# Splitting the GpSimd variance sums and powers of four normalisations into halves of four tiles

**Trace summary.** The page is one execution under the profiler, slowest core; times in us unless marked ns, Lnnn a source line. Parts: engine busy times, 40 slices in busy tenths (PEclk is TensorE's granted clock), DMA queues, the critical chain, the costliest instruction groups (busy, mean ns, idle before and its releaser), DMA issues.

```text
span 744.9 us, 9327 instructions
## 1 busy us (share of the span) xinstructions
PE 649.2 (87%) x2952; PEld 457.5 (61%) x2952; DVE 519.6 (70%) x1533; ACT 395.9 (53%) x697; POOL 380.5 (51%) x373
## 2 busy tenths in 40 slices
PE   4666759997999889997999889997999999899996
PEld 2544446665675666665675666666675766566674
DVE  6995367649883888649883898649882887268552
ACT  2504634675547735675547735674447642564543
POOL 2714243466554764466554764466554543445453
PEclk9556958999999999999999999999999999899998
DMA  8200020000020003000020003000010002000100
GB/s 243 60 0 1 29 57 1 0 1 15 18 83 1 0 15 100 1 1 14 22 79 0 2 14 101 0 1 15 17 56 0 1 15 72 0 2 14 43 15 15
DMA packets 29649, 20.92 MB, mean 28 GB/s; under 512 B 2144, under 2 KB 27680, under 8 KB 29600
## 3 DMA queue, kind: packets, MB, share of 16 engines
q1 hardware_dynamic: 29600, 20.33, 8.7%
HBM read 11.93 MB, written 4.19 MB: 22 GB/s over the span
## 4 chain that ended last, share of the span: by engine, by line
PE 52%; DVE 23%; ACT 12%; POOL 7%; issue 4%; DMA 1%; SPq 0%; POOLq 0%; DVEq 0%; ACTq 0%
PE psR L407 7%; DVE un L885 5%; PE psA L290 4%; PE psA L292 3%; ACT u L584 3%; PE psA L291 3%; PE psB L290 3%; POOL hid_l L807 3%; PE psB L292 3%; PE psB L291 3%; PE psY L290 3%; DVE hid L1070 3%; PE psR L380 3%; PE psC L465 2%; PE psR L319 2%
## 5 line engine op out<-in xcount | busy, mean ns | idle before, releaser
L807 POOL TENSOR_TENSOR hid_l<-hid,hid_h 128x512 fp32r<-128x512 f32 x144 | 186.4, 1294 | 257.9 <-ACT hid_h L669 257.3
L1061 DVE TENSOR_TENSOR gu<-psB,g 128x512 f32<-128x512 f32 x128 | 87.8, 686 | 134.5 <-ACT g L662 120.2
L662 ACT ACTIVATE g<-psA 128x512 f32<-128x512 f32 x128 | 75.5, 590 | 101.2 <-PE psA L292 100.6
L669 ACT ACTIVATE hid_h<-hid 128x512 fp32r<-128x512 f32 x144 | 90.3, 627 | 67.1 <-DVE hid L1070 60.4
L1070 DVE TENSOR_TENSOR hid<-psC,gu 128x512 f32<-128x512 f32 x128 | 87.7, 685 | 7.7 <-PE psC L465 5.2
L290 PE MATMUL psY<-hid_h,w_h 128*128 128x512 f32 x144 | 64.1, 445 | 8.9 <-POOL hid_l L807 8.4
L465 PE MATMUL psC<-combT,sel 128*128 128x512 f32 x128 | 58.3, 455 | 13.1 <-DVE hid L1070 10.8
L407 PE MATMUL psR<-gf,f 128*128 128x512 f32 x128 | 63.8, 592 | 0.0
L290 PE MATMUL psA<-h_h,w_h 128*128 128x512 f32 x128 | 62.6, 489 | 0.4
L291 PE MATMUL psY<-hid_h,w_l 128*128 128x512 f32 x144 | 57.9, 402 | 0.0
L292 PE MATMUL psY<-hid_l,w_h 128*128 128x512 f32 x144 | 57.7, 400 | 0.0
(11 more groups left out here) (210 smaller groups left out, 1486.6 us busy)
## 6 DMA issues: line engine op xcount, KB each, us to landing
xa<-in_x SPq DMA_DIRECT2D x16, 256.0 KB, 3.3
xb<-in_x SPq DMA_DIRECT2D x16, 256.0 KB, 4.3
Xo<-X SPq DMA_DIRECT2D x8, 512.0 KB, 3.2
out<-o SPq DMA_DIRECT2D x16, 256.0 KB, 2.3
X<-in_w1T SPq DMA_DIRECT2D x1, 512.0 KB, 5.4
Xo<-in_w3T SPq DMA_DIRECT2D x1, 512.0 KB, 6.2
h2T<-in_w2T SPq DMA_DIRECT2D x1, 512.0 KB, 6.2
y<-in_sel SPq DMA_DIRECT2D x1, 512.0 KB, 6.0
```

Of the source, the lines that this page charges most:

```text
L662: act.activation(g[:, n % 2, :], psA[:, :], ACT.Silu).then_inc(silu_done, 1)
L669: act.activation(hid_h[rows, n % 3, :], hid[rows, n % 3, :], ACT.Copy).then_inc(hid_hi, 1)
L807: pool.tensor_tensor(hid_l[:, n % 3, :], hid[:, n % 3, :], hid_h[:, n % 3, :].bitcast(F32), ALU.subtract).then_inc(hid_lo, 1)
L1061: dve.tensor_tensor(gu[:, n % 2, :], psB[:, :], g[:, n % 2, :], ALU.mult).then_inc(gu_ready, 1)
```

**Starting point.**

| | before |
|---|---|
| time, median of 3 runs | 746.67 us (745.27 to 748.35) |
| the profiled execution: its time, its span | 746.72 us, 744.9 us |
| busy TensorE matmul / VectorE / ScalarE / GpSimd | 649.2 / 519.6 / 395.9 / 380.5 us |
| chain that ended last: TensorE, VectorE, ScalarE, GpSimd | 52%, 23%, 12%, 7% |
| mean granted TensorE clock, share of full | 0.936 |
| TensorE transposes (L319) idle, waiting for the scaled tiles of VectorE | 24.9 us, 16 times |
| VectorE's scaling (L885) idle, waiting for GpSimd's power | 4.2 us, 8 times |

**Computes.**

```python
h = _layernorm(x) * (1 + ca) + sa                 # "x"
x_norm = _layer_norm(h, ln1_w, ln1_b)             # "h", ahead of the attention
h2 = _layer_norm(h + attn, ln2_w, ln2_b)          # "x1", ahead of the MLP
x = x + ga * attention_block(h)
h = _layernorm(x) * (1 + cb) + sb                 # "X", ahead of the experts
x = x + gb * experts(h)
```

**Patch.** The two operations `var + eps` and the power are issued for tiles 0 to 3 and then for tiles 4 to 7. `bn_aggr` signals after four tiles and again after eight. VectorE's scaling of the first stream for "x1" and "X" waits for the first half's power alone; `-mean` and `shift` stay whole and are issued with and after the second half.

```diff
@@ -761,13 +761,16 @@
 
             def inv_std(name, s):
 
-                pool.wait_ge(mv_done[name], s + 1)
-                pool.tensor_tensor(ve[name][:, :], mv[name][:, :, 1], eps[:, :], ALU.add).then_inc(ve_done[name], 1)
-                pool.tensor_tensor(negm[name][:, :], mv[name][:, :, 0], minus[:, :], ALU.mult).then_inc(negm_done[name], 1)
-                pool.wait_ge(ve_done[name], s + 1)
-                pool.tensor_tensor(rstd[name][:, :], ve[name][:, :], expo[:, :], ALU.pow).then_inc(rstd_done[name], 1)
+                for q in range(2):
+                    own = slice(q * TILES, q * TILES + TILES)
+                    pool.wait_ge(mv_done[name], 2 * s + q + 1)
+                    pool.tensor_tensor(ve[name][:, own], mv[name][:, own, 1], eps[:, own], ALU.add).then_inc(ve_done[name], 1)
+                    if q == 1:
+                        pool.tensor_tensor(negm[name][:, :], mv[name][:, :, 0], minus[:, :], ALU.mult).then_inc(negm_done[name], 1)
+                    pool.wait_ge(ve_done[name], 2 * s + q + 1)
+                    pool.tensor_tensor(rstd[name][:, own], ve[name][:, own], expo[:, own], ALU.pow).then_inc(rstd_done[name], 1)
                 pool.wait_ge(negm_done[name], s + 1)
-                pool.wait_ge(rstd_done[name], s + 1)
+                pool.wait_ge(rstd_done[name], 2 * s + 2)
                 pool.tensor_tensor(shift[name][:, :], negm[name][:, :], rstd[name][:, :], ALU.mult).then_inc(shift_done[name], 1)
 
             def modrow(r, s, q):
@@ -877,7 +880,8 @@
                 dve.wait_ge(st_done[name], s + 1)
                 for k in range(8):
                     last = dve.bn_aggr(mv[name][:, k, :], stats[name][:, k, :])
-                last.then_inc(mv_done[name], 1)
+                    if k % TILES == TILES - 1:
+                        last.then_inc(mv_done[name], 1)
 
             def normalise(dst, src, name, q):
                 for t in range(TILES):
@@ -959,7 +963,7 @@
 
             def a_norm2(s):
 
-                dve.wait_ge(rstd_done["x1"], s + 1)
+                dve.wait_ge(rstd_done["x1"], 2 * s + 1)
                 normalise(un, x1, "x1", 0).then_inc(u2_ready, 1)
 
             def a_u2hi(s):
@@ -986,7 +990,7 @@
                     last.then_inc(st_done["X"], 1)
 
             def a_norm3(s):
-                dve.wait_ge(rstd_done["X"], s + 1)
+                dve.wait_ge(rstd_done["X"], 2 * s + 1)
                 normalise(un, X, "X", 0).then_inc(u3_ready, 1)
 
             def a_h2hi(s, q):
```

**After the run.** The edit hardly moved the run time (+0.22%).

The kernel takes 748.03 us after the change (median of 20 runs, 745.11 to 749.66) against 746.25 us before (20 runs, 743.9 to 748.35): 1.0022 times as long, with a 95% interval of 1.0013 to 1.0031. The profiled execution took 748.6 us, its span is 746.7 us, and its mean granted TensorE clock is 0.937 (0.936 before). Lines behind the changed functions carry numbers 3 or 4 higher than before: L885 is now L889, L807 is L810.

The account below looks back on a forecast made before the run. The prediction took TensorE's wait for the transposes of the scaled tiles, in "x1" and "X" of each step, as the bound. Its terms summed to 8 x 0.6 = +4.8 us, taken as 4: 750.5 us, range 744 to 756.

Parts of the forecast that it names:

- A half should take about 0.9 us: GpSimd's power in each normalisation: taken as mostly proportional to columns, so a half takes about 0.9 us against 1.64 whole.
- the sequence ends about 0.4 us later: GpSimd's serial chain: one more sum, start and wait make the second half, shift and next hid_l about 0.4 us later.
- In "x1" VectorE can start 0.3 us earlier at most: VectorE's scaling in "x1": it idles only 0.30 us beforehand, so it can start at most 0.3 us earlier.
- ScalarE will end 0.4 us later, and the transposes of both streams with it: +0.4 us a step: ScalarE's scaling in "x1": it waits for shift, ends 0.4 us later and delays both transposes, about +0.4 us a step.
- In "X" VectorE does not wait for the power at all, and a longer sequence holds its tiles a little longer: +0.1 us a step: VectorE's scaling in "X": its tiles appear held up while GpSimd works, and a longer sequence adds 0.1 us a step.
- hid_l comes later after three of the four sequences: another +0.1 us a step: TensorE's wait for hid_l, 8.4 us in all: hid_l comes 0.4 us later after three sequences, +0.1 us a step.
- The sum: 0.6 us a step, 4.8 in all, taken as 4: Whole kernel: 8 x 0.6 = +4.8 us, taken as 4 us because part will be absorbed.
- the factor 8: Whole kernel: the 0.6 us loss of a step was multiplied by 8, giving +4.8 us.
- The rival that the prediction named: VectorE's scaling in "X" escapes a 1.3 us hold per step, "x1" loses 0.3: about 739 us; over 0.5% faster, chance 0.15.

**Why the prediction had the longer sequence right and its cost wrong.**

**What decided the time.** The kernel has four normalisations: "x" and "h", whose tiles ScalarE alone scales, and "x1" and "X", where VectorE scales one stream and ScalarE the other. The change does two things, and they nearly cancel. Halving the operations makes each of GpSimd's four sequences 0.5 to 0.6 us longer (2.36 us before, 2.88 after in "x1"), since a power of four columns takes 1.01 us where one of eight takes 1.64; that alone, with VectorE waiting for both halves, brings the kernel to 1.0147 times its old time, about 11 us. Letting VectorE start on the first half gives most of it back: with the early release the kernel is at 1.0022 times, 1.6 us. In a steady step both pairs of normalisations lose alike: 84.2 us with halves for "x1" and "X" alone and 84.2 with halves for "x" and "h" alone, against 83.8 without and 84.6 with all. But only "x1" and "X" have a user of the early half, and with their halves alone the first two steps gain 1.8 us where five steady ones lose 2.2: that leaves the kernel at 1.0008 times (0.9998 to 1.0019), where halves of "x" and "h" alone leave it at 1.0033 (1.0019 to 1.0047).

**A half should take about 0.9 us, and the sequence ends about 0.4 us later.** Nearly right: 1.01 us, and 0.5 to 0.6 us. One column took 0.56 us (the median; the mean was 0.58), four 1.01, eight 1.64, so a power costs about 0.4 us and 0.155 us for every column. A control showed that this length by itself is dear: the old kernel with a spare power of one column in each sequence, 0.56 us of work that nobody reads, took 1.0162 times as long.

**In "x1" VectorE can start 0.3 us earlier at most; ScalarE will end 0.4 us later, and the transposes of both streams with it: +0.4 us a step.** ScalarE did end 0.5 us later, but the step lost only 0.17 us there. The chain of waits shows why. Before the change it ran from the power over VectorE's scaling and the transposes to u2T_h, ScalarE's copy of the transposed tiles, and the first GELU of the MLP, gf (start us, us, what):

```profile
301.30 1.27 POOL hid_l L807
302.90 1.60 POOL rstd_x L768
304.53 0.43 DVE un L885 x2
305.05 1.56 DVE un L885 x2
306.65 0.67 PE psR L319 x4
307.34 0.60 ACT u2T_h L627
...
311.82 0.69 ACT gf L633
```

After it, VectorE is out of the chain, which runs over the second half's power, shift and ScalarE:

```profile
299.44 1.27 POOL hid_l L810
300.95 1.01 POOL rstd_x L771
302.27 0.98 POOL rstd_x L771
303.62 1.65 ACT un L584 x4
305.27 0.48 ACT g L662
305.75 0.48 ACT u2T_h L627
306.25 1.28 ACT L607
307.54 1.26 ACT u L607 x2
308.81 1.28 ACT L633
310.11 0.69 ACT gf L633
```

From the start of hid_l to the first gf it was 10.52 us (301.30 to 311.82) and is 10.67 (299.44 to 310.11). ScalarE's four tiles come half a microsecond later, but the first stream has been transposed by the time they are done, so ScalarE goes on to u2T_h without the wait for TensorE that it had before. VectorE started only 0.4 us earlier, but ended 1.35 us earlier, counted from the start of hid_l (5.29 us before, 306.59 less 301.30; 3.94 after, 303.38 less 299.44), for a reason that the prediction saw only for "X": its four tiles no longer meet hid_l. Before, the third tile ran from 305.05 to 306.34, 1.29 us, beside hid_l from 304.90 to 306.26; after, none of the 32 of "x1" took over 0.37. The Trainium skill, SBUF — State Buffer, section "Who interferes with whom", describes such a stall: VectorE and GpSimd share a pair of ports, and in VectorE's two-port modes the second to issue waits for the whole instruction of the first; the 1.29 us beside hid_l agree.

**In "X" VectorE does not wait for the power at all, and a longer sequence holds its tiles a little longer: +0.1 us a step.** The size was near on the mean (0.19 us, plus nothing in the stretch before), the way was another. VectorE's four tiles got shorter, 3.16 to 2.06 us, since one of them is held instead of two. But GpSimd's sequence is 0.62 us longer, and ScalarE takes its tiles that much later (3.58 us behind the start of the hid_l ahead of the sequence before, 4.20 after) and is now the one that is late. Its copies h2T began 7.36 us after that hid_l before (333.57 to 340.93) and 7.33 after (332.28 to 339.61), though the transposes were ready 1.1 us sooner. VectorE, done early, sits idle for ScalarE's g, and TensorE's wait moves behind VectorE's next operations: before the transposes of "X" it was idle 2.28 us and is now 1.16, but for the product gu that stands behind q and k it was idle 0.98 us and is now 2.43. VectorE's idle time after the change, and TensorE's before and then after:

```profile
339.22 0.69 DVE L1065 TENSOR_TENSOR gu<-psB,g 128x512 f32<-128x512 f32 x1 [1.43 <-ACT g L662]
```

```profile
348.24 0.50 PE L290 MATMUL psB<-h_h,w_h 128*128 128x512 f32 x1 [0.98 <-DVE gu L1061]
```

```profile
347.45 0.50 PE L290 MATMUL psB<-h_h,w_h 128*128 128x512 f32 x1 [2.43 <-DVE gu L1065]
```

The work that moved forward also met GpSimd elsewhere. Groups of VectorE's operations for q and k (L920 before, L924 after), with busy us and mean ns of one behind the first bar, before and then after:

```profile
L920 DVE SCALAR_TENSOR_TENSOR kT<-u,rqk 64x512 f32<-64x512 f32 x16 | 17.9, 1120 | 0.5
...
L920 DVE SCALAR_TENSOR_TENSOR qT<-u,rqk 64x512 f32<-64x512 f32 x16 | 15.2, 951 | 0.3
```

```profile
L924 DVE SCALAR_TENSOR_TENSOR kT<-u,rqk 64x512 f32<-64x512 f32 x16 | 20.6, 1288 | 0.5
...
L924 DVE SCALAR_TENSOR_TENSOR qT<-u,rqk 64x512 f32<-64x512 f32 x16 | 20.2, 1260 | 0.3
```

They take 1,288 and 1,260 ns after the change, 1,120 and 951 before, with the same work: 7.7 us more in all. Of the 18.3 us by which the scalings got shorter (40.8 us busy before, 22.5 after) that much came back here as busy time. Whether it cost time is not shown: in one of the steps before the change q and k together took as long (6.04 us, 341.42 to 347.46) as in the same step after it (6.12, 340.55 to 346.67), and that step was one of the shorter ones.

**hid_l comes later after three of the four sequences: another +0.1 us a step.** Too small, and not the dearest path: TensorE's wait for hid_l grew from 8.4 to 10.6 us in all, 0.3 us a step, but shift holds ScalarE's scaling of "x" too, which the prediction put at nothing. "x" costs 0.41 us a step. Rows of GpSimd's last hid_l ahead of the sequence of "x" and of ScalarE's scaling of "x" behind it, from the timelines of the same step, before and then after:

```profile
326.90 1.29 POOL L807 TENSOR_TENSOR hid_l<-hid,hid_h 128x512 fp32r<-128x512 f32 x1 [4.29 <-ACT hid_h L669]
...
330.71 1.65 ACT L584 ACTIVATE u<-xa,shift_x,rstd_x 128x128 f32<-128x128 f32 x4
```

```profile
325.20 1.29 POOL L810 TENSOR_TENSOR hid_l<-hid,hid_h 128x512 fp32r<-128x512 f32 x1 [4.29 <-ACT hid_h L669]
...
329.42 1.65 ACT L584 ACTIVATE u<-xa,shift_x,rstd_x 128x128 f32<-128x128 f32 x4 [0.42 <-POOL shift_x L774]
```

From hid_l to ScalarE's scaling it was 3.81 us (326.90 to 330.71), without a wait for GpSimd; it is 4.22 (325.20 to 329.42), and ScalarE sits idle 0.42 us for shift. Before the change the sequence ended just in time, 0.24 us ahead of that scaling; the delay went straight through, and the chain of waits, which ran over TensorE's matmuls and ScalarE's g to that scaling before, runs over GpSimd's powers and shift after. "h" cost nothing: its shift comes 0.6 us later, and nothing of that is left by the next step.

**The sum: 0.6 us a step, 4.8 in all, taken as 4.** The steady step lost 0.8 us, a little more; that it is near is partly luck, since "x1" was put too high (0.4 for 0.17) and "x" was left out (0.41). The step that failed is the factor 8: the prediction took every step for a steady one. In the first two steps the early start is worth more than the length costs: 1.9 us were gained from the first k to the second step's MLP, where the sum has a loss of 1.2, and where the kernel without the early release lost 2.7 us (102.6 us before, 100.7 after, 105.3 without it). From there on the profiled executions lost 4.1 us in five steps and 0.7 in the rest, 4.8 us, so 2.9 remain; 1.1 us less in the setup, which the change does not touch, makes the 1.8 us by which they differ. The medians differ by 1.8 us too; how much of the setup's difference is in them is not shown. In step 0 no hid_l separates the sequence from the four large operations xg. GpSimd's first xg, VectorE's scaling of "x1" and ScalarE's u2T_h in that step, from the timelines before and then after:

```profile
68.14 1.36 POOL L792 TENSOR_TENSOR xg<-x,modr 128x512 f32<-128x512 f32 x1
...
67.77 3.15 DVE L885 TENSOR_SCALAR un<-x,mv_x,rstd_x 128x128 f32<-128x128 f32 x4 [0.86 <-POOL rstd_x L768]
...
71.66 0.60 ACT L627 ACTIVATE u2T_h<-psR 128x512 fp32r<-128x512 f32 x1 [1.81 <-PE psR L319]
```

```profile
67.38 1.29 POOL L795 TENSOR_TENSOR xg<-x,modr 128x512 f32<-128x512 f32 x1
...
66.45 1.10 DVE L889 TENSOR_SCALAR un<-x,mv_x,rstd_x 128x128 f32<-128x128 f32 x4
...
69.01 0.57 ACT L627 ACTIVATE u2T_h<-psR 128x512 fp32r<-128x512 f32 x1
```

Before, VectorE's scaling began at 67.77, the first xg at 68.14, and the four tiles took 3.15 us, as the last two were held by two of GpSimd's operations (1.28 and 1.42 us). After, they take 1.10 us from 66.45, and xg, which begins at 67.38, holds none of them. From the start of ScalarE's scaling (68.21 before, 67.46 after) u2T_h came 3.45 us later before and 1.55 after; the granted clock did not bring this, as TensorE was at its lower level for 27.2 us from the first k to that step's MLP before and for 27.6 after. The rival that the prediction named, that VectorE escapes a hold of 1.3 us a step in "X", did happen, but the steady step kept nothing of it, since ScalarE came later and TensorE's wait moved behind q and k. In the first step VectorE's escape in "x1" did shorten the run.

**What to carry to other kernels.**

Before an operation is cut in two, its fixed part has to be known: two lengths of it in a trace, or one spare copy of another length, give it, and on an engine that works in program order every later operation comes that much later. Signal early only where someone waits for the early part; here the split without a user ("x" and "h") was pure loss. What an early start is worth shows in whom it lets an engine avoid, and it is not the same in the fill of a pipeline as in its steady steps, so a sum should be made for both. Where two engines share the work in front of a third, the later one sets the gain: here VectorE ended 1.35 us earlier in "x1", and ScalarE, half a microsecond late, set the time.

**What the runs showed of the hardware.**

- GpSimd's power over 128 partitions took 0.56 us for one column, 1.01 for four and 1.64 for eight, where its sum of four or of eight columns took 0.20 us.
- GpSimd's power did not hold VectorE. In a step after the change, VectorE's four tiles of "x1" ran from 302.27 to 303.38, beside a power from 302.23 to 303.24, and took 0.28 us apiece; the power kept its 1.01 us. The Trainium skill, SBUF — State Buffer, section "Who interferes with whom", says of the shared ports that "Whoever issues first gets the shared pair for the whole instruction"; for the power this measurement differs. For hid_l over 512 columns it agrees in "x1" before the change (tile from 305.05, 1.29 us; hid_l from 304.90, 1.36 us), but not in "X", where the tile began at 337.02, ahead of hid_l at 337.08, and was the one held (1.43 us). Why they differ was not tried, and GpSimd's times in the profile are rough.
- Two scalings of 128 columns overlap on VectorE in the profile: each is recorded with 0.34 us, and four take 1.11 us.
- Before the change, three of five steady steps had TensorE at its lower level (granted 0.50, 1.2 GHz) for 3.4 us, from within 1.5 us of the start of the transposes of "X", and took 0.4 us longer than the two steps in which it stayed at the higher one; TensorE had been idle 2.3 us for those transposes in all five.
